# Attention slots: new key scaled on ACT, three changes of order on PE, ACT and DVE

## The chip, the core and the metric

One Trainium2 chip, one NeuronCore. Five engines take part, each with its own in-order program: PE (TensorE, matrix products and transposes into PSUM), DVE (VectorE), ACT (ScalarE), POOL (GpSimd) and SP (issues the DMAs). They wait for each other through semaphores. The metric is the device time of one execution in microseconds, lower is better; the kernel before takes 1688.88 us (median of 3 runs, 1684.33 to 1689.07).

## The reference

Four residual layers on x of shape (8, 128, 512), all fp32. The first three (a routed LoRA, a gated MLP with LoRA, a linear layer with LoRA) are not touched. The fourth is grouped attention with a paged cache; the change lies in it:

```python
def _L3_cond_ref(x, Wq, Wk, Wv, Wo, q_norm_w, k_norm_w, k_cache, v_cache, block_table, cache_seqlens):
    q = jnp.einsum('bsd,ed->bse', x, Wq).reshape(bsz, seqlen, HQ, D)     # HQ = 32
    k = jnp.einsum('bsd,ed->bse', x, Wk).reshape(bsz, seqlen, HK, D)     # HK = 8, D = 128
    v = jnp.einsum('bsd,ed->bse', x, Wv).reshape(bsz, seqlen, HK, D)
    q = _rope(_rmsnorm(q, q_norm_w), pos)
    k = _rope(_rmsnorm(k, k_norm_w), pos)
    ...
    k_all = jnp.concatenate([kc, k], axis=1)      # 512 cached keys and 128 new ones
    v_all = jnp.concatenate([vc, v], axis=1)
    ...
    scores = jnp.einsum('bqhd,bkhd->bhqk', q, k_all) * SCALE
    scores = jnp.where(valid[:, None, None, :], scores, -1e+30)
    probs = jax.nn.softmax(scores, axis=-1)
    o = jnp.einsum('bhqk,bkhd->bqhd', probs, v_all)
    return jnp.einsum('bse,de->bsd', o.reshape(bsz, seqlen, HQ * D), Wo)
```

## The kernel before

The first 507 us of the span are layers 0 to 2 and the preparation of attention; what follows is `attention`, which the change alone touches. It works in 64 units: one of 8 key heads (each with its 4 query heads) for one of 8 batch rows. The program of every engine is one loop over slots, `for u in SLOTS`, written out by hand: in slot u an engine does its share of unit u's scores, softmax and values, of unit u+1's keys, of unit u+2's query projection and of unit u-1's output projection. The order in these loops is the order on the engine; nothing reorders it. Helpers are empty for units that do not exist.

fp32 products are made of three products of a high and a low part (fp32r): `product` at L925, L926, L927. The high part is a cast on ACT, the low part a subtraction on DVE (of cached keys, cached values and weights, on POOL). So each operand passes PE, PSUM, ACT, DVE and comes back to PE. Short names used below, with the line of the kernel before:

- PE: S0 to S3 = `scores` of the four heads (6 products of 320 columns each); KV = `project_kv` of u+1, in two halves of 6 products of 256 columns; OUT = `project_out` of u-1 (12 products of 512); TP0 to TP4 = `turn_probs`, 4 transposes each (L987); Q0 to Q3 = `project_q` of u+2, 3 products each; V0 to V4 = `values`, 3 products each; TQ = `turn_queries` of u+1, 4 transposes of roped queries (L1009) and one of the new key `k_normed` (L1010). S2 needs M0 and S3 needs M1 (they share PSUM banks), TP0 needs all four N, V(c) needs PL(c), TQ needs the scaled key, S0 of the next slot needs the queries' low part.
- DVE: M0 to M3 = `masked_scores` (L1233); R0 to R3 = `inverse_sum` (L1242); N0 to N3 = `scale_probs` (L1248); `add_out` (L1263); PL0 to PL4 = `probs_lo` (L1255); `scale_keys` (L1272); `queries_lo` (L1278, L1279); OL = `output_lo` (L1285).
- ACT: E0 to E3 = `exps` (L1042); `new_keys` (L1053, L1055); `split_cache` (L1063 to L1069); PH0 to PH4 = `probs_hi` (L1078); `weights_hi` (L1097, one block of the next head's weights a slot, two in the last two slots of a head); QH = `queries_hi` (L1084, L1085); `new_queries` (L1105); `query_squares` (L1124); OH = `output_hi` (L1113).
- POOL: `rope_queries` (L1169 to L1173), `rope_keys` (L1182 to L1186), `norm_factors` (L1195, L1197: the factors by which queries and the new key are normed), then the low parts of the cache (L1203 to L1209) and of weights (L1219).

The functions that the change touches and their callers:

Of the kernel before, what the change touches and what calls it, by code (L numbers as in the profile page):

```python
# [26 lines left out]
REP = HQ // HK  # L27
# [34 lines left out]
ALU = mybir.AluOpType  # L62
ACT = mybir.ActivationFunctionType
# [705 lines left out]
def attention(nc, a, out, const, banks, acc, x_scratch, row_scratch, kv_scratch):  # L769
# [15 lines left out]
    with ExitStack() as ctx:  # L785
# [56 lines left out]
        def unit(u):  # L842
            return 0 <= u < UNITS
# [79 lines left out]
        def _(pe):  # L923
# [5 lines left out]
            def scores(u, h):  # L929
                if not unit(u):  # L930
                    return
                if h == 0:
                    pe.wait_ge(k_lo, u + 1)
                    pe.wait_ge(qt_lo, u + 1)
                elif h >= 2:
                    pe.wait_ge(masked, REP * u + h - 1)
                pair = score_pair(h)
                for n in range(2):
                    last = product(pair[:, n, :], (qT[:, 0, h, :], qT[:, 1, h, :]),
                                   [kT[:, i, n * HALF_KEYS:(n + 1) * HALF_KEYS] for i in range(2)], True, True)  # L940
                last.then_inc(s_filled, 1)

            def project_kv(u, chunks):
                if not unit(u):
                    return
                if chunks[0] == 0:
                    pe.wait_ge(q_copied, u + 1)
                wait_weights(pe, u, 4 + chunks[0] // 2)
                for c in chunks:
                    at = slice(c % 2 * 2 * DH, (c % 2 + 1) * 2 * DH)  # L950
                    last = product(KV, [xb[u % 2][:, i, c, :] for i in range(2)],
                                   [weights(u, i)[:, 4 + c // 2, at] for i in range(2)], c == 0, c == C - 1)
                if c == C - 1:
                    last.then_inc(kv_filled, 1)
# [23 lines left out]
            def turn_probs(u, c):  # L978
                if not unit(u):
                    return  # L980
                g = (KC + 1) * u + c
                if c == 0:
                    pe.wait_ge(scaled, REP * (u + 1))
                if g >= 2:
                    pe.wait_ge(pt_lo, g - 1)
                for h in range(REP):
                    last = pe.transpose(PT[g % 2][:, h * T:(h + 1) * T], probs[:, h, c * P:(c + 1) * P], ident)  # L987
                last.then_inc(pt_filled, 1)
# [12 lines left out]
            def turn_queries(u):  # L1001
                if not unit(u):
                    return
                pe.wait_ge(q_roped, u + 1)
                pe.wait_ge(k_scaled, u + 1)
                if u >= 1:
                    pe.wait_ge(masked, REP * u)
                for h in range(REP):
                    pe.transpose(QT[:, h * T:(h + 1) * T], roped[:, h, :], ident)  # L1009
                pe.transpose(KTN, k_normed[:, :], ident).then_inc(qt_filled, 1)  # L1010

            for u in SLOTS:
                scores(u, 0)
                scores(u, 1)
                project_kv(u + 1, range(0, 2))
                scores(u, 2)
                project_kv(u + 1, range(2, C))
                scores(u, 3)
                for j in range(REP):
                    project_out(u - 1, j)  # L1020
                turn_probs(u, 0)
                project_q(u + 2, 0)
                turn_probs(u, 1)
                project_q(u + 2, 1)
                values(u, 0)
                turn_probs(u, 2)
                project_q(u + 2, 2)
                values(u, 1)
                turn_probs(u, 3)
                turn_queries(u + 1)  # L1030
                values(u, 2)
                turn_probs(u, 4)
                project_q(u + 2, 3)
                values(u, 3)
                values(u, 4)

        @block.scalar
        def _(act):
# [73 lines left out]
                    act.wait_ge(out_filled, u)  # L1112
                nc.scalar.copy(oT[:, 0, :], OUT).then_inc(o_hi, 1)  # L1113

            def query_squares(u):
                if not unit(u):
                    return
                act.wait_ge(q_copied, u + 1)
                if u >= 1:
                    act.wait_ge(q_squared, u)  # L1120
                if u >= 2:
                    act.wait_ge(factors, u - 1)
                for h in range(REP):
                    last = nc.scalar.activation(squares[:, h, :], q_new[:, h, :], ACT.Square, accum_out=ss[u % 2][:, h:h + 1])  # L1124
                last.then_inc(q_squared, 1)

            for i in range(6):
                weights_hi(i)
            for u in SLOTS:
                for h in range(REP):  # L1130
                    exps(u, h)
                new_keys(u + 1)
                split_cache(u + 1)
                probs_hi(u, 0)
                probs_hi(u, 1)
                probs_hi(u, 2)
                if u == -1:
                    for i in range(6, BLOCKS):
                        weights_hi(i)
                for i in new_blocks(u):  # L1140
                    weights_hi(i)
                probs_hi(u, 3)
                queries_hi(u + 1)
                probs_hi(u, 4)
                new_queries(u + 2)
                query_squares(u + 2)
                output_hi(u)

        @block.gpsimd
        def _(pool):  # L1150
# [71 lines left out]
        def _(dve):  # L1222
# [39 lines left out]
                    dve.wait_ge(out_added, u - NB + 1)  # L1262
                nc.vector.tensor_tensor(acc[:, u % NB, :], OUT, acc[:, u % NB, :], ALU.add).then_inc(out_added, 1)  # L1263

            def scale_keys(u):
                if not unit(u):
                    return
                dve.wait_ge(factors, u + 1)
                dve.wait_ge(k_roped, u + 1)
                if u >= 1:  # L1270
                    dve.wait_ge(qt_filled, u)
                nc.vector.tensor_scalar(k_normed[:, :], roped[:, REP, :], factor[u % 2][:, 4:5], None, ALU.mult).then_inc(k_scaled, 1)  # L1272

            def queries_lo(u):
                if not unit(u):
                    return
# [12 lines left out]
            for u in SLOTS:  # L1289
                masked_scores(u, 0)  # L1290
                masked_scores(u, 1)
                inverse_sum(u, 0)
                masked_scores(u, 2)
                scale_probs(u, 0)
                inverse_sum(u, 1)
                masked_scores(u, 3)
                scale_probs(u, 1)
                inverse_sum(u, 2)
                scale_probs(u, 2)
                inverse_sum(u, 3)  # L1300
                scale_probs(u, 3)
                add_out(u - 1)
                probs_lo(u, 0)
                scale_keys(u + 1)
                probs_lo(u, 1)
                probs_lo(u, 2)
                if u == -1:
                    for i in range(6, BLOCKS):
                        first_weights_lo(i)
                probs_lo(u, 3)  # L1310
                queries_lo(u + 1)
                probs_lo(u, 4)
                output_lo(u)


_INS = ['x', 'itok_B_0_7', 'itok_B_2_6', 'itok_B_0_23', 'itok_Bx16_0_63', 'itok_B_207_1644', 'L0_cond_W', 'L0_cond_Wr', 'L0_cond_A',
# [30 lines left out]
```

## Time and profile before

| | value |
|---|---|
| runs, median (lowest to highest) | 1688.88 us (1684.33 to 1689.07) |
| the profiled execution | 1688.18 us |
| its span, first to last instruction | 1686.5 us |
| PE busy in the span | 1557.2 us, 92% |
| DVE / ACT / POOL busy | 976.0 / 874.0 / 807.6 us (58% / 52% / 48%) |
| attention, first S0 to last S0 | 1150.1 us: 63 slots, 18.25 us each |

The busy times are shares of a span with different stages in it, and the ends of PE's products are modelled. In attention a running product of 512 columns is listed with 0.39 us but the next one starts 0.23 us after it, so PE's idle time is read from starts, not from busy time.

### The profile page before, as it was taken

The page shows a single profiled execution, that of the slowest core. Times are in us where ns is not written, and L with a number is a line of the kernel's source. Part 1 is how long each engine was busy: PE and PEld are TensorE (multiplying, and loading weights), DVE is VectorE, ACT ScalarE, POOL GpSimd, SP SyncE. Part 2 cuts the span into 40 slices and gives each one's busy share as a digit, 9 for nine tenths or more (in the row PEclk, how much of TensorE's full clock was granted, in tenths as well). Part 3 has the DMA queues.
Part 4 walks back from the last instruction along what each step waited for, and adds up shares of the span by engine and source line. Part 5 has one row for each costly group of instructions (what it writes and reads, how often), then busy time and mean ns, then how long its engine had stood idle before and what let it go on. Part 6 is the DMA issues. An engine that isn't in the chain of part 4 may idle for free.

```text
span 1686.5 us, 24392 instructions
## 1 busy us (share of the span) xinstructions
PE 1557.2 (92%) x7931; PEld 1207.0 (72%) x7931; DVE 976.0 (58%) x1947; ACT 874.0 (52%) x2234; POOL 807.6 (48%) x1006
## 2 busy tenths in 40 slices
PE   7799999999538999999999999999999999999996
PEld 5546766765227877877877877877887887787784
DVE  2423233232536766766766676676676676676664
ACT  1302231220226666666666666666666666666663
POOL 5400000000356566566666666656666666666551
PEclk7799999999859999999999999999999999999999
DMA  7705556300264334334333333333333333333321
GB/s 195 196 17 163 175 175 181 106 1 0 100 237 126 93 123 116 91 118 123 91 118 116 98 116 105 110 108 108 115 96 116 113 98 117 110 104 105 91 66 51
DMA packets 193851, 189.06 MB, mean 112 GB/s; under 512 B 142346, under 2 KB 147467, under 8 KB 191683
## 3 DMA queue, kind: packets, MB, share of 16 engines
q1 hardware_dynamic: 191266, 183.99, 37.1%
q0 software_dynamic: 2464, 3.57, 0.9%
q8 instruction: 63, 1.03, 0.3%
q14 instruction: 58, 0.47, 0.1%
HBM read 176.51 MB, written 44.56 MB: 131 GB/s over the span
## 4 chain that ended last, share of the span: by engine, by line
PE 40%; POOL 12%; DVE 11%; issue 4%; ACT 2%; DMA 1%; POOLq 0%; ACTq 0%; SPq 0%
PE banks L925 13%; PE banks L927 11%; PE banks L926 11%; DVE k_normed L1272 5%; POOL factor L1197 4%; PE banks L987 3%; DVE probs L1233 3%; POOL roped L1182 3%; DVE pT L1255 2%; POOL roped L1186 2%; PE banks L1009 2%; POOL crossed L1184 1%; POOL crossed L1183 1%; ACT kv_new L1053 1%; POOL ss_eps L1195 1%
## 5 line engine op out<-in xcount | busy, mean ns | idle before, releaser
L1255 DVE TENSOR_TENSOR pT<-banks,pT 128x512 fp32r<-128x512 f32 x320 | 214.6, 686 | 158.4 <-ACT pT L1078 153.7
L1078 ACT CAST pT<-banks 128x512 fp32r<-128x512 f32 x320 | 186.8, 584 | 226.1 <-PE banks L987 226.0
L1042 ACT ACTIVATE probs<-probs,stat 128x640 f32<-128x640 f32 x256 | 211.9, 829 | 167.7 <-DVE stat L1233 167.7
L925 PE MATMUL banks<-w,xb 128*128 128x512 f32 (+1 forms) x512 | 196.9, 385 | 39.3 <-DVE w L1225 38.0
L1233 DVE CUSTOM_DVE_ANT_0 probs<-banks,row,factor 128x640 f32<-128x640 f32 x256 | 220.8, 881 | 18.2 <-PE banks L927 12.9
L987 PEld LDWEIGHTS banks<-const,probs 128*128 128x128 f32 x1280 | 154.8, 140 | 67.1 <-DVE probs L1248 31.5
L987 PE MATMUL banks<-const,probs 128*128 128x128 f32 x1280 | 195.8, 276 | 4.7 <-DVE probs L1248 3.8
L925 PE MATMUL banks<-pT,v 128*128 128x512 f32 x320 | 150.2, 470 | 35.1 <-DVE pT L1255 34.3
L1182 POOL TENSOR_TENSOR roped<-kv_new,row 128x128 f32<-128x128 f32 x64 | 51.7, 808 | 258.9 <-ACT kv_new L1053 258.9
L927 PE MATMUL banks<-w,xb 128*128 128x512 f32 (+1 forms) x512 | 175.3, 342 | 0.0
L926 PE MATMUL banks<-w,xb 128*128 128x512 f32 (+1 forms) x512 | 175.0, 342 | 0.0
L722 POOL TENSOR_SCALAR rope_w<-rope_w 128x64 f32<-128x64 f32 x1 | 0.4, 431 | 362.3 <-POOLq L467 362.3
L925 PE MATMUL banks<-kT,qT 128*128 128x320 f32 x512 | 165.1, 322 | 5.7 <-DVE qT L1279 5.3
L927 PE MATMUL banks<-kT,qT 128*128 128x320 f32 x512 | 159.0, 311 | 0.0
L926 PE MATMUL banks<-kT,qT 128*128 128x320 f32 x512 | 158.5, 309 | 0.0
L1169 POOL TENSOR_TENSOR roped<-q_new,row 128x512 f32<-128x512 f32 x64 | 84.0, 1312 | 154.2 <-ACT q_new L1105 146.8
L1248 DVE TENSOR_SCALAR probs<-probs,sums 128x640 f32<-128x640 f32 x256 | 141.9, 554 | 4.6
L925 PEld LDWEIGHTS banks<-pT,v 128*128 128x128 f32 x320 | 59.9, 187 | 111.4 <-DVE pT L1255 87.5
L925 PEld LDWEIGHTS banks<-w,xb 128*128 128x128 f32 x512 | 98.4, 192 | 41.8 <-issue 38.0
L927 PE MATMUL banks<-pT,v 128*128 128x512 f32 x320 | 126.9, 397 | 0.0
L926 PE MATMUL banks<-pT,v 128*128 128x512 f32 x320 | 126.0, 394 | 0.0
L1272 DVE TENSOR_SCALAR k_normed<-roped,factor 128x128 f32<-128x128 f32 x64 | 82.5, 1289 | 55.4 <-POOL factor L1197 55.4
(204 smaller groups left out, 3687.4 us busy)
## 6 DMA issues: line engine op xcount, KB each, us to landing
row<-row_scratch SPq DMA_DIRECT2D x64, 576.0 KB, 3.8
kv_scratch<-in_L_cond_kv_pages SPq DMA_DIRECT2D x128, 256.0 KB, 3.1
xb<-x_scratch SPq DMA_DIRECT2D x64, 512.0 KB, 4.7
w_raw<-in_L_cond_weights SPq DMA_DIRECT2D x80, 256.0 KB, 3.2
k_raw<-kv_scratch SPq DMA_DIRECT2D x64, 256.0 KB, 3.3
v_raw<-kv_scratch SPq DMA_DIRECT2D x64, 256.0 KB, 2.8
row_scratch<-rows SPq DMA_DIRECT2D x8, 576.0 KB, 3.0
x_scratch<-xs SPq DMA_DIRECT2D x8, 512.0 KB, 2.6
```

The lines of the kernel that those rows point to most:

```text
L925: pe.matmul(dst, w[0], x[0], start=start, stop=False)
L926: pe.matmul(dst, w[0], x[1], start=False, stop=False)
L927: return pe.matmul(dst, w[1], x[0], start=False, stop=stop)
L987: last = pe.transpose(PT[g % 2][:, h * T:(h + 1) * T], probs[:, h, c * P:(c + 1) * P], ident)
L1042: nc.scalar.activation(probs[:, h, :], probs[:, h, :], ACT.Exp, bias=stat[:, h:h + 1], scale=-1.0, accum_out=sums[:, 0, h:h + 1]).then_inc ...
L1078: nc.scalar.copy(pT[g % 2][:, 0, :], PT[g % 2]).then_inc(pt_hi, 1)
L1169: nc.gpsimd.tensor_tensor(roped[:, 0:REP, :], q_new[:, :, :], whole(0), ALU.mult)
L1182: nc.gpsimd.tensor_tensor(roped[:, REP, :], k, tab[:, DH:2 * DH], ALU.mult)
L1233: nc.vector.tensor_tensor_reduce(out=probs[:, h, :].rearrange("p (n k) -> p n k", n=2), in0=score_pair(h), in1=row[u % 2][:, 4 * DH:ROW].r ...
L1248: nc.vector.tensor_scalar(probs[:, h, :], probs[:, h, :], sums[:, 1, h:h + 1], None, ALU.mult).then_inc(scaled, 1)
L1255: nc.vector.tensor_tensor(pT[g % 2][:, 1, :], PT[g % 2], pT[g % 2][:, 0, :].bitcast(fp32), ALU.subtract).then_inc(pt_lo, 1)
L1272: nc.vector.tensor_scalar(k_normed[:, :], roped[:, REP, :], factor[u % 2][:, 4:5], None, ALU.mult).then_inc(k_scaled, 1)
```

## The change

Four things, all in the order or the place of work in a slot; no work is added or removed.

1. `scale_keys` leaves DVE (behind PL0) for ACT, behind PH2, as an activation Copy with the factor as scale.
2. On PE, S3 now stands ahead of the second half of KV, so the four scores follow with one half of KV between them.
3. On PE, TQ moves from behind TP3 to behind TP4; QH on ACT and `queries_lo` on DVE move behind PH4 and PL4 in the same way.
4. OL moves from the end of DVE's slot u to behind M1 of slot u+1; R and N stand in another order there. On ACT, OH goes between the second and the third square of `query_squares`.

```diff
 @block.tensor
                 scores(u, 2)
+                scores(u, 3)
                 project_kv(u + 1, range(2, C))
-                scores(u, 3)
 ...
                 turn_probs(u, 3)
-                turn_queries(u + 1)
                 values(u, 2)
                 turn_probs(u, 4)
+                turn_queries(u + 1)
                 project_q(u + 2, 3)
 @block.scalar
+            def scale_keys(u):
+                if not unit(u):
+                    return
+                act.wait_ge(factors, u + 1)
+                act.wait_ge(k_roped, u + 1)
+                if u >= 1:
+                    act.wait_ge(qt_filled, u)
+                nc.scalar.activation(k_normed[:, :], roped[:, REP, :], ACT.Copy, scale=factor[u % 2][:, 4:5]).then_inc(k_scaled, 1)
 ...
                 probs_hi(u, 2)
+                scale_keys(u + 1)
 ...
                 probs_hi(u, 3)
+                probs_hi(u, 4)
                 queries_hi(u + 1)
-                probs_hi(u, 4)
                 new_queries(u + 2)
-                query_squares(u + 2)
+                query_squares(u + 2, range(0, 2))
                 output_hi(u)
+                query_squares(u + 2, range(2, REP))
 @block.vector
-            def scale_keys(u):
 ...
-                nc.vector.tensor_scalar(k_normed[:, :], roped[:, REP, :], factor[u % 2][:, 4:5], None, ALU.mult).then_inc(k_scaled, 1)
 ...
                 masked_scores(u, 1)
+                output_lo(u - 1)
+                masked_scores(u, 2)
                 inverse_sum(u, 0)
-                masked_scores(u, 2)
+                masked_scores(u, 3)
                 scale_probs(u, 0)
                 inverse_sum(u, 1)
-                masked_scores(u, 3)
+                inverse_sum(u, 2)
                 scale_probs(u, 1)
-                inverse_sum(u, 2)
                 scale_probs(u, 2)
                 inverse_sum(u, 3)
                 scale_probs(u, 3)
                 add_out(u - 1)
                 probs_lo(u, 0)
-                scale_keys(u + 1)
                 probs_lo(u, 1)
 ...
                 probs_lo(u, 3)
+                probs_lo(u, 4)
                 queries_lo(u + 1)
-                probs_lo(u, 4)
-                output_lo(u)
```

DVE from `add_out` to M1 of the next slot, before (L1263 add_out, L1255 PL, L1272 scale_keys, L1278 and L1279 queries_lo, L1285 OL, L1233 M):

```order
L1263 TENSOR_TENSOR acc<-banks,acc 128x512
L1255 TENSOR_TENSOR pT<-banks,pT 128x512
L1272 TENSOR_SCALAR k_normed<-roped,factor 128x128
L1255 TENSOR_TENSOR pT<-banks,pT 128x512 x3
L1278 TENSOR_TENSOR kT<-banks,kT 128x128
L1279 TENSOR_TENSOR qT<-banks,qT 128x512
L1255 TENSOR_TENSOR pT<-banks,pT 128x512
L1285 TENSOR_TENSOR oT<-banks,oT 128x512
L1233 ISA probs,stat<-banks,row,factor 128x640
```

There the key's scaling stands among the PL, and PL4 behind `queries_lo`. The same stretch after the change (L1276 add_out, L1268 PL, L1282 and L1283 queries_lo, L1246 M, L1289 OL, L1255 R, L1261 N):

```order
L1276 TENSOR_TENSOR acc<-banks,acc 128x512
L1268 TENSOR_TENSOR pT<-banks,pT 128x512 x5
L1282 TENSOR_TENSOR kT<-banks,kT 128x128
L1283 TENSOR_TENSOR qT<-banks,qT 128x512
L1246 ISA probs,stat<-banks,row,factor 128x640
L1246 ISA stat 128x1
L1246 ISA probs,stat<-banks,row,factor 128x640
L1246 ISA stat 128x1
L1289 TENSOR_TENSOR oT<-banks,oT 128x512
```

The five PL now follow each other without the key's scaling among them, and OL stands behind two M instead of ahead of them.

ACT from PH0 to OH, before (L1078 PH, L1097 a weight block, L1084 and L1085 QH, L1105 new_queries, L1124 squares, L1113 OH):

```order
L1078 CAST pT<-banks 128x512 x3
L1097 CAST w<-w_raw 128x512
L1078 CAST pT<-banks 128x512
L1084 CAST kT<-banks 128x128
L1085 CAST qT<-banks 128x512
L1078 CAST pT<-banks 128x512
L1105 COPY q_new<-banks 128x512
L1124 ACTIVATE squares,ss<-q_new 128x128 x4
L1113 CAST oT<-banks 128x512
```

There QH stands ahead of the last PH. The same stretch after (L1122 is scale_keys, L1134 the squares):

```order
L1078 CAST pT<-banks 128x512 x3
L1122 ACTIVATE k_normed<-roped,factor 128x128
L1097 CAST w<-w_raw 128x512
L1078 CAST pT<-banks 128x512 x2
L1084 CAST kT<-banks 128x128
L1085 CAST qT<-banks 128x512
L1105 COPY q_new<-banks 128x512
L1134 ACTIVATE squares,ss<-q_new 128x128 x2
L1113 CAST oT<-banks 128x512
```

The key's scaling now stands between PH2 and the weight block, ahead of PH3, and QH behind PH4.

PE from TP3 to Q3 after the change (L987 TP3 and TP4, L925 to L927 V2 and then Q3, L1009 and L1010 TQ); before, the two TQ rows stood right behind the first row:

```order
L987 MATMUL banks<-const,probs 128x128 x4
L925 MATMUL banks<-pT,v 128x512
L926 MATMUL banks<-pT,v 128x512
L927 MATMUL banks<-pT,v 128x512
L987 MATMUL banks<-const,probs 128x128 x4
L1009 MATMUL banks<-const,roped 128x128 x4
L1010 MATMUL banks<-const,k_normed 128x128
L925 MATMUL banks<-w,xb 128x512
```

TQ now comes one V and one TP later.

## Rows read from the trace of the kernel before

**Rows 1.** Busy time, first S0 to last S0: us, busy (count) by engine, clock, DMA.

```profile
507.20:1657.30 1150.10, 1112.74 (x6277) 913.34 (x6278) 795.64 (x1636) 751.24 (x2020) 729.95 (x889) 1.00 0.37 106
```

**Rows 2.** Waits of the whole span: who <- for whom, total us, times, longest.

```profile
PEld banks L925 <- DVE pT L1255: 87.5, 127, 1.4
```

**Rows 3.** Timeline of PE, one slot: start, us, engine, operation [idle before <-releaser].

```profile
910.44 0.31 PE L925 MATMUL banks<-kT,qT 128*128 128x320 f32 x1
...
912.91 0.41 PE L925 MATMUL banks<-kT,qT 128*128 128x320 f32 x1
...
918.01 0.39 PE L927 MATMUL banks<-w,oT 128*128 128x512 f32 x1
918.40 0.66 PE L987 MATMUL banks<-const,probs 128*128 128x128 f32 x4
...
920.79 0.47 PE L925 MATMUL banks<-pT,v 128*128 128x512 f32 x1
...
922.25 0.39 PE L926 MATMUL banks<-w,xb 128*128 128x512 f32 x1
922.48 0.40 PE L927 MATMUL banks<-w,xb 128*128 128x512 f32 x1
923.35 0.50 PE L925 MATMUL banks<-pT,v 128*128 128x512 f32 x1 [0.47 <-DVE pT L1255]
...
924.59 0.60 PE L1009 MATMUL banks<-const,roped 128*128 128x128 f32 x4
...
927.43 0.40 PE L927 MATMUL banks<-pT,v 128*128 128x512 f32 x1
927.84 0.51 PE L925 MATMUL banks<-pT,v 128*128 128x512 f32 x1
...
928.65 0.31 PE L925 MATMUL banks<-kT,qT 128*128 128x320 f32 x1
```

**Rows 4.** Timeline of DVE, the same slot.

```profile
911.36 0.69 DVE L1285 TENSOR_TENSOR oT<-banks,oT 128x512 fp32r<-128x512 f32 x1 [1.79 <-ACT oT L1113]
911.96 0.87 DVE L1233 CUSTOM_DVE_ANT_0 probs<-banks,row,factor 128x640 f32<-128x640 f32 x1
...
915.67 0.88 DVE L1233 CUSTOM_DVE_ANT_0 probs<-banks,row,factor 128x640 f32<-128x640 f32 x1 [0.16 <-PE banks L927]
...
917.79 0.55 DVE L1248 TENSOR_SCALAR probs<-probs,sums 128x640 f32<-128x640 f32 x1
...
921.41 1.28 DVE L1272 TENSOR_SCALAR k_normed<-roped,factor 128x128 f32<-128x128 f32 x1 [0.76 <-POOL factor L1197]
922.62 1.27 DVE L1255 TENSOR_TENSOR pT<-banks,pT 128x512 fp32r<-128x512 f32 x2
...
926.34 0.68 DVE L1279 TENSOR_TENSOR qT<-banks,qT 128x512 fp32r<-128x512 f32 x1
```

**Rows 5.** Timeline of ACT, the same slot.

```profile
917.43 0.35 ACT L1053 COPY kv_new<-banks 128x256 f32<-128x256 f32 x1
...
920.24 0.59 ACT L1078 CAST pT<-banks 128x512 fp32r<-128x512 f32 x1 [0.31 <-PE banks L987]
922.22 0.59 ACT L1078 CAST pT<-banks 128x512 fp32r<-128x512 f32 x1 [1.39 <-PE banks L987]
...
925.50 0.59 ACT L1085 CAST qT<-banks 128x512 fp32r<-128x512 f32 x1
```

**Rows 6.** Timeline of POOL, the same slot.

```profile
917.85 0.81 POOL L1182 TENSOR_TENSOR roped<-kv_new,row 128x128 f32<-128x128 f32 x1 [4.13 <-ACT kv_new L1053]
...
921.35 1.26 POOL L1203 TENSOR_TENSOR kT<-k_raw,kT 128x512 fp32r<-128x512 f32 x1
```

**Rows 7.** Timeline of the first slot: N0 beside the end of rope_queries.

```profile
512.64 1.29 POOL L1173 TENSOR_TENSOR roped<-roped,crossed 128x512 f32<-128x512 f32 x1
...
512.95 1.33 DVE L1248 TENSOR_SCALAR probs<-probs,sums 128x640 f32<-128x640 f32 x1
```

**Rows 8.** Groups by line, ACT: operation xcount | busy us, mean ns | idle before.

```profile
L1069 ACT CAST v<-kv_new 128x128 fp32r<-128x128 f32 x64 | 18.8, 294 | 0.0
```

More of the change, by code:

```diff
@@ L1113, in output_hi, with query_squares @@
                 nc.scalar.copy(oT[:, 0, :], OUT).then_inc(o_hi, 1)
-            def query_squares(u):
+            def scale_keys(u):
                 if not unit(u):
                     return
-                act.wait_ge(q_copied, u + 1)
+                act.wait_ge(factors, u + 1)
+                act.wait_ge(k_roped, u + 1)
                 if u >= 1:
[L1120 to L1123, printed above, removed]
+                    act.wait_ge(qt_filled, u)
+                nc.scalar.activation(k_normed[:, :], roped[:, REP, :], ACT.Copy, scale=factor[u % 2][:, 4:5]).then_inc(k_scaled, 1)
+            def query_squares(u, heads):
+                if not unit(u):
+                    return
+                if heads[0] == 0:
+                    act.wait_ge(q_copied, u + 1)
+                    if u >= 1:
+                        act.wait_ge(q_squared, u)
+                    if u >= 2:
+                        act.wait_ge(factors, u - 1)
+                for h in heads:
                     last = nc.scalar.activation(squares[:, h, :], q_new[:, h, :], ACT.Square, accum_out=ss[u % 2][:, h:h + 1])
-                last.then_inc(q_squared, 1)
+                if heads[-1] == REP - 1:
+                    last.then_inc(q_squared, 1)
             for i in range(6):
@@ L1263, in add_out @@
                 nc.vector.tensor_tensor(acc[:, u % NB, :], OUT, acc[:, u % NB, :], ALU.add).then_inc(out_added, 1)
-            def scale_keys(u):
[L1266 to L1271, printed above, removed]
-                nc.vector.tensor_scalar(k_normed[:, :], roped[:, REP, :], factor[u % 2][:, 4:5], None, ALU.mult).then_inc(k_scaled, 1)
             def queries_lo(u):
```

## The prediction

> **What bounds the kernel now.** I read the stretch of attention first, then the list of waits, then one slot of the timeline, engine by engine. From the first S0 to the last, 63 slots take 1150.1 us at a granted clock of 1.00 of full speed, with PE busy 97% of it and DVE, ACT and POOL between 63% and 69% [rows 1]. So PE is the engine that must be fed, and the clock has nothing to give. PE's busy time hides small holes, so I read starts. The slot that I take begins with S0 at 910.44 and the next S0 is at 928.65: 18.21 us [rows 3]. A running product of 512 columns takes 0.23 us from start to start (922.25 to 922.48). Against that pace four places are late [rows 3]:
> - V1: the product ahead of it starts at 922.48, V1 could follow at 922.71 and starts at 923.35, 0.64 late; and its first product is listed with 0.50 instead of 0.39, another 0.11 for a weight load that nothing covers. Together 0.75.
> - V4: 927.43 + 0.23 = 927.66 against 927.84, and again 0.51: 0.18 + 0.11 = 0.29 (the 0.11 taken over from V1).
> - TP0: 918.01 + 0.23 = 918.24 against 918.40: 0.16.
> - The first products of S2 (0.41 against 0.31) and V0 (0.47 against 0.39) show 0.10 and 0.08.
>
> The list of waits says how often: weight loads of V waited 127 times for a PL, that is twice a slot [rows 2]. So the slot shown is the usual one.
>
> Who makes V1 late is seen on DVE. PL1 could start when PH1 is done, at 920.24 + 0.59 = 920.83 [rows 5]. But `scale_keys` stands ahead of it: DVE waits 0.76 for the factors, then the instruction takes 1.28, and PL1 starts at 922.62 [rows 4]. PL2, listed with it, ends at 923.89. So PL1 is 1.8 us late, and V1 behind it. The 1.28 is no work: ACT's 128x128 cast takes 294 ns [rows 8]. Beside the scaling stands POOL's L1203, from 921.35 to 922.61 [rows 6], and the scaling ends 0.08 after it, at 922.69. A DVE instruction that reads and writes SBUF waits there for POOL's to end. The Trainium skill (SBUF — State Buffer, Who interferes with whom) says why: DVE in a two-port mode and GpSimd take a shared port pair as an exclusive lock, whoever issues first keeps it for the whole instruction. The trace agrees, with those 0.08 us.
>
> **The change part by part.** I count from S0 of a slot, so 910.44 is 0.
>
> *The scaling on ACT.* It leaves DVE, so PL1 follows PH1 and V1 does not wait: 0.75 a slot. PL0 to PL4 then find DVE free. On ACT I take 0.29 [rows 8], with 0.29 and 1.28 as ends, the latter if ACT had to wait like DVE. Its place is behind PH2, which ended at 12.37 (922.22 + 0.59) [rows 5]. The added wait is for the factors; behind it on ACT are the weight block, PH3, PH4 and QH. The factors are ready just ahead of L1203, at 10.9 [rows 6]; the chain that makes them starts with `new_keys` at 6.99 [rows 5], which gets earlier (below), so they come at about 10.2. PH2 can't end before about 12. The cover is over 1.5 us, and the price of the wait is nothing. PH3 may be delayed by 0.1 to 0.3 in the two slots of eight with two weight blocks, but V3 is far behind TP3 (V2, TP4, TQ, Q3), so that costs nothing either.
>
> The Trainium skill (ScalarE: Activation LUTs, Rules for kernel authors) speaks against this part: multiply on VectorE, not on ScalarE. By that rule nothing is gained here and the time stays at 1688 (the third rival).
>
> The rows don't bear that out: the instruction held DVE for 1.28 [rows 4], and ACT does a copy of that shape in 0.29 [rows 8].
>
> *S3 ahead of KV's second half.* That half is 6 products of 256 columns, 6 x 0.23 / 2 = 0.69 by the pace. S3 ends 0.69 earlier, KV that much later. KV's copy `new_keys` waits behind E3 on ACT anyway, so nobody waits for KV. Before, M3 started at 915.67, 5.23 after S0, and it waited for S3 (0.16 idle ahead of it) [rows 4]. It can now start at about 4.5.
>
> *OL behind M1.* Before, OL at 911.36 and M0 at 911.96 [rows 4]: M0 was held by OL, so S2, which needs M0, was late by its 0.10. That goes. OL now costs its 0.60 between M1 and M2. M2 waits for S2's end at about 3.5 and M1 ends at about 2.8, so the 0.60 is covered. OUT, which needs OL, starts at about 5. If that cover were gone, the price would be 0.6 on the way to TP0.
>
> *N0 and R1 behind M3.* From M3 to the end of N3 were 918.34 - 915.67 = 2.67 [rows 4]. Now N0 and R1 lie there as well. From M3 to N3's start, 2.12, were M3, N1, R2, N2, R3; with 0.8 for M3 an N and an R take 0.66. So N3 ends at 4.52 + 2.67 + 0.66 = 7.85 against 7.90 before. Two gains on DVE are given back here. PE, without S2's 0.10, is through with OUT at 7.70 (before 7.80). TP0 waits 0.15 to 0.25, against 0.16. I take 0.19: a loss of 0.03.
>
> *TQ behind TP4.* V3 and V4 no longer stand behind `queries_lo`: PL4 goes ahead of it. V4's 0.29 goes. What is late next is S0. From TQ's start to QH's end were 926.09 - 924.59 = 1.50 [rows 3, 5], then `queries_lo` to 927.02 [rows 4], 2.43 in all. Between TQ and the next S0 lie now TQ itself (0.60 is listed for four of its transposes; I take 0.55 until the next product starts) and Q3, V3, V4 (nine products, 2.07): 2.62. The cover is 0.19, less what the semaphore takes. The price is between 0 and 0.15; I take 0.03. If ACT is late with PH4, this is where it shows at once.
>
> *OH among the squares* moves OH ahead; nobody waits for the last two squares until the factors, 8 us later. Nothing.
>
> V0's 0.08 goes because PL0 comes earlier: `split_cache` on ACT, ahead of PH0, starts 0.7 earlier with M3.
>
> *The sum.* Gone: 0.75 + 0.29 + 0.10 + 0.08 = 1.22. Given back: 0.03 + 0.03. Left 1.16 a slot, so a slot of 17.05, times 63 = 73 us. Prologue and the last unit, where the loop has no such overlap, I count at nothing. The profiled execution takes 1688.2 (0.7 under the median of the runs), so 1688.2 - 73 = **1615 us**.
>
> **The rivals.**
> - *S0 becomes the late one.* QH behind PH4, squares and `new_queries` behind it: if ACT or DVE is 0.4 late there, S0 pays 0.4 a slot, 25 us: 1640. For it speaks the small cover (0.19), against it that ACT stands idle ahead of PH2 (1.39) [rows 5].
> - *N3 meets rope_keys.* POOL's L1182 started at 917.85, 0.06 behind N3, and took 0.81 [rows 4, 6]: it waited for N3. Now N2 starts 0.8 + 2 x 0.66 = 2.12 after M3 and L1182 again 2.18 after it, so N2 goes first, POOL follows, and N3 finds POOL at work. By the small delays I expect under 0.1. If POOL wins at N2 and again at N3, TP0 is later by up to 0.46 + 0.3: 1645 to 1660.
> - *The wait only moves*: the slot stays 18.2 because another chain is as long, or ACT's scaling is as slow: 1688. Against it, the loop through V1 is the only one that shows idle time of over 0.3 on PE.
> - *Slower: rope_queries under the N.* In the first slot N0 started beside POOL's L1173 and took 1.33, ending 0.35 after it [rows 7], instead of 0.55. Were `rope_queries`, four instructions, to lie under N0 to N3 in every slot, two or more N would pay 0.78 each, 1.6 against 1.16 gained: 28 us slower, 1716. It decides when `rope_queries` ends later than N0's start. Before, POOL was through with it 4.13 ahead of L1182, at 913.72 or 3.3 after S0 [rows 6]; with the queries' copy behind QH I put that at 3.7, and N0 at 4.5 + 0.8 = 5.3, so it needs a further 1.6 of delay. The Trainium skill's page on SBUF (same section) would have every such meeting block in full; the first slot agrees.
>
> **How the numbers follow.** Forecast (TP0 and S0 as counted, 1602 to 1626) 0.62; S0 late 0.16; N3 blocked 0.10; still better, with TP0's wait gone too (1688 - 63 x 1.43 = 1598) 0.04; unchanged 0.04; slower 0.04. Measurement can tell about 0.3%, 5 us. Faster is the sum of the first four, 0.92; within 0.3% 0.04; slower 0.04. The range reaches from 1600 to 1642: the forecast, nearly all of S0 late, and a part of N3 blocked.
>
> **What would show it.** A period of 16.9 to 17.2 between two S0. The wait of V's weight loads for PL, 127 times before, nearly gone. `k_normed` on ACT with about 0.3 us and no idle time ahead of it. PL1 right behind PH1. TP0's first transpose some 0.2 behind the pace, waiting for N3. Little or no idle time ahead of S0. The prediction is wrong if TP0 or S0 wait by more than 0.4, or if ACT idles for the factors and PH3 comes late.

## The result, and the profile after

| | before | after |
|---|---|---|
| runs, median (lowest to highest) | 1688.97 us (1684.33 to 1693.05, 4 runs) | 1591.11 us (1589.75 to 1592.77, 4 runs) |
| after / before, 95% interval | | 0.9422 [0.9395, 0.9449] |
| span of the profiled execution | 1686.5 us | 1590.7 us |
| first S0 to last S0, 63 slots | 1150.1 us | 1055.0 us |
| one slot of the timeline, S0 to S0 | 18.21 us | 16.70 us |

The kernel became 5.8% faster, 98 us, where 73 were forecast; 1591 lies below the range. The 63 slots give 95.1 of the 95.8 us by which the span shrank, 1.51 a slot against a forecast of 1.16.

The same stretch as in [rows 1], in the kernel after (from, to, length; then busy time and count of PE, weight loads, DVE, ACT, POOL; clock; DMA):

```profile
506.50:1561.50 1055.00, 1050.96 (x6276) 918.71 (x6276) 713.19 (x1573) 776.84 (x2083) 736.32 (x889) 1.00 0.39 115
```

PE is busy 99.6% of it (97% before). The count of its instructions is the same but for one: the holes went, not work. Its idle time fell by only 33 us (37.4 to 4.0); the other 62 us had been listed as busy, since first products behind a wait were listed longer and modelled ends hide short gaps. DVE has 63 instructions and 82 us less (795.64 to 713.19), of which 63 scalings of 1.28 make 81; ACT has 26 us more (751.24 to 776.84), 63 of 0.41.

From the list of waits (engine, tile and line, releaser: us in total, times, longest), one more row of the kernel before:

```profile
PE banks L925 <- DVE pT L1255: 34.3, 67, 1.3
```

The kernel after:

```profile
PEld banks L987 <- DVE probs L1261: 16.8, 64, 2.7
PE banks L925 <- DVE pT L1268: 3.5, 6, 1.1
PEld banks L925 <- DVE pT L1268: 2.8, 4, 1.1
```

The weight loads of V waited for a PL 127 times and 87.5 us [rows 2], now 4 times and 2.8 us; its products 67 times and 34.3 us, now 6 times and 3.5 us. TP0's weight loads still wait for N3 in all 64 units, 16.8 us together, but beside OUT's last products: TP0 itself is on time, as the rows below show. Slot 910.52 to 927.22 of PE answers to [rows 3] (start, us, operation):

```profile
910.52 0.33 PE L925 MATMUL banks<-kT,qT 128*128 128x320 f32 x1
...
913.01 0.31 PE L925 MATMUL banks<-kT,qT 128*128 128x320 f32 x1
...
914.62 0.31 PE L927 MATMUL banks<-kT,qT 128*128 128x320 f32 x1
...
918.00 0.39 PE L927 MATMUL banks<-w,oT 128*128 128x512 f32 x1
918.22 0.61 PE L987 MATMUL banks<-const,probs 128*128 128x128 f32 x4
...
920.27 0.40 PE L927 MATMUL banks<-w,xb 128*128 128x512 f32 x1
920.50 0.39 PE L925 MATMUL banks<-pT,v 128*128 128x512 f32 x1
...
922.11 0.40 PE L927 MATMUL banks<-w,xb 128*128 128x512 f32 x1
922.34 0.40 PE L925 MATMUL banks<-pT,v 128*128 128x512 f32 x1
...
926.30 0.39 PE L927 MATMUL banks<-pT,v 128*128 128x512 f32 x1
926.53 0.39 PE L925 MATMUL banks<-pT,v 128*128 128x512 f32 x1
...
926.99 0.40 PE L927 MATMUL banks<-pT,v 128*128 128x512 f32 x1
927.22 0.33 PE L925 MATMUL banks<-kT,qT 128*128 128x320 f32 x1
```

Each pair is a product and the group behind it: TP0 0.22 behind OUT, V0, V1 and V4 0.23 behind their neighbours, the next S0 0.23 behind V4's last product. S2 is listed with 0.31 (0.41 before), V1 and V4 with 0.39 to 0.40 (0.50 and 0.51), TP0 with 0.61 (0.66). Only S0 still pays a little: its first product is listed with 0.33 (0.31 before), and the next one starts about 0.02 later than it did.

### The profile page after: what moved, and what is told of

It reads as the page before. It is cut to its first block, busy times and chain, and to the rows that moved or that the text cites. A ratio compares the mean times of both kernels' runs of the same rounds, so it can differ in the third digit from the quotient of the medians.

```text
span 1590.7 us, 24392 instructions
## 1 busy us (share of the span) xinstructions
PE 1495.1 (94%) x7931; PEld 1212.5 (76%) x7931; DVE 891.9 (56%) x1883; ACT 899.9 (57%) x2298; POOL 814.0 (51%) x1006
## 4 chain that ended last, share of the span: by engine, by line
PE 66%; DVE 1%; DMA 1%; ACT 0%; POOL 0%; issue 0%; SPq 0%; POOLq 0%; DVEq 0%
PE banks L925 19%; PE banks L927 18%; PE banks L926 18%; PE banks L987 9%; PE banks L1009 2%; DMA w_raw<-in_L_cond_weights 1%; PE banks L1010 0%; DVE probs L1246 0%; DVE pT L1268 0%; DVE probs L1261 0%; ACT pT L1078 0%; DVE w L1238 0%; ACT w L1097 0%; POOL roped L1182 0%; DVE oT L1289 0%
## 5 line engine op out<-in xcount | busy, mean ns | idle before, releaser
L1268 DVE TENSOR_TENSOR pT<-banks,pT 128x512 fp32r<-128x512 f32 x320 | 221.3, 692 | 228.6 <-ACT pT L1078 228.6
L1078 ACT CAST pT<-banks 128x512 fp32r<-128x512 f32 x320 | 187.8, 587 | 186.8 <-PE banks L987 178.8
L1246 DVE CUSTOM_DVE_ANT_0 probs<-banks,row,factor 128x640 f32<-128x640 f32 x256 | 221.2, 883 | 95.8 <-PE banks L927 92.3
L925 PE MATMUL banks<-w,xb 128*128 128x512 f32 (+1 forms) x512 | 196.6, 384 | 40.0 <-DVE w L1238 38.0
L987 PE MATMUL banks<-const,probs 128*128 128x128 f32 x1280 | 192.4, 273 | 3.1 <-DVE probs L1261 3.1
L987 PEld LDWEIGHTS banks<-const,probs 128*128 128x128 f32 x1280 | 154.4, 140 | 51.4 <-DVE probs L1261 16.8
L927 PE MATMUL banks<-w,xb 128*128 128x512 f32 (+1 forms) x512 | 174.9, 342 | 0.0
L925 PE MATMUL banks<-kT,qT 128*128 128x320 f32 x512 | 160.6, 314 | 5.0 <-DVE qT L1283 4.7
L927 PE MATMUL banks<-kT,qT 128*128 128x320 f32 x512 | 158.9, 310 | 0.0
L1261 DVE TENSOR_SCALAR probs<-probs,sums 128x640 f32<-128x640 f32 x256 | 136.4, 554 | 2.3
L1195 POOL TENSOR_TENSOR roped<-kv_new,row 128x128 f32<-128x128 f32 x64 | 39.5, 617 | 190.7 <-ACT kv_new L1053 190.7
L925 PE MATMUL banks<-pT,v 128*128 128x512 f32 x320 | 132.0, 413 | 3.5 <-DVE pT L1268 3.5
L925 PEld LDWEIGHTS banks<-w,xb 128*128 128x128 f32 x512 | 98.1, 192 | 42.2 <-issue 37.9
L927 PE MATMUL banks<-pT,v 128*128 128x512 f32 x320 | 126.8, 396 | 0.0
L926 PE MATMUL banks<-pT,v 128*128 128x512 f32 x320 | 125.5, 392 | 0.0
L925 PEld LDWEIGHTS banks<-kT,qT 128*128 128x128 f32 x512 | 96.6, 189 | 17.8 <-issue 17.4
L927 PEld LDWEIGHTS banks<-w,xb 128*128 128x128 f32 x512 | 97.7, 191 | 11.5
```

Of the source, the lines that this page charges most:

```text
L925: pe.matmul(dst, w[0], x[0], start=start, stop=False)
L926: pe.matmul(dst, w[0], x[1], start=False, stop=False)
L927: return pe.matmul(dst, w[1], x[0], start=False, stop=stop)
L1078: nc.scalar.copy(pT[g % 2][:, 0, :], PT[g % 2]).then_inc(pt_hi, 1)
L1195: nc.gpsimd.tensor_tensor(roped[:, REP, :], k, tab[:, DH:2 * DH], ALU.mult)
L1246: nc.vector.tensor_tensor_reduce(out=probs[:, h, :].rearrange("p (n k) -> p n k", n=2), in0=score_pair(h), in1=row[u % 2][:, 4 * DH:ROW].r ...
```

## The experiments

**1. The scaling's move alone.** The kernel before, with `scale_keys` on ACT behind PH2 and nothing else:

```diff
 @block.scalar
                 probs_hi(u, 2)
+                scale_keys(u + 1)
 @block.vector
                 probs_lo(u, 0)
-                scale_keys(u + 1)
                 probs_lo(u, 1)
```

> The kernel before, with the new key's scaling on ACT behind PH2 and nothing else changed. Theory (the scaling on DVE held PL1, and with it V1): V1's 0.75 us a slot go, the 0.29 at V4, the waits at TP0, S2 and V0 stay: 1688 - 63 x 0.75 = 1641. Rival (the wait only moves to another chain of the same length): 1688 stays. Second rival (the scaling carries nearly the whole gain of the change): 1600 or less.

Measured: 1638.2 us, 0.9707 [0.969, 0.9724] of the time before (the ratio with its 95% interval, here and below), a slot of 17.46: 0.75 less, to the hundredth what V1 was counted at. DVE and ACT there:

```profile
1064.86 0.69 DVE L1265 TENSOR_TENSOR pT<-banks,pT 128x512 fp32r<-128x512 f32 x1 [0.20 <-ACT pT L1078]
```

```profile
1066.70 0.40 ACT L1122 ACTIVATE k_normed<-roped,factor 128x128 f32<-128x128 f32 x1
```

PL1 now waits for ACT's PH1 alone, and the scaling takes 0.40. V4's wait stays: 65 times in its list of waits. The third rival, that the wait only moves, has fallen.

**2. Was the 1.28 a wait for POOL?** The kernel before, with the scaling still on DVE; on POOL the short low part of the new value (128x128) goes ahead of the long one of the cached keys (128x512), and its wait for `v_hi` with it:

```diff
                 pool.wait_ge(k_hi, u + 1)
+                nc.gpsimd.tensor_tensor(v[u % 2][:, 1, KC, :], kv_new[:, 1, :], ..., ALU.subtract)
                 nc.gpsimd.tensor_tensor(kT[:, 1, 0:L]..., ALU.subtract).then_inc(k_lo, 1)
 ...
-                nc.gpsimd.tensor_tensor(v[u % 2][:, 1, KC, :], kv_new[:, 1, :], ..., ALU.subtract).then_inc(v_lo, 1)
```

> The kernel before, scaling still on DVE; on POOL only the order behind the factors is changed: the 128x128 low part of the new values (0.48 us) goes ahead of the 128x512 low part of the cached keys (1.27 us). Theory (the 1.28 us of the scaling are the wait for POOL's instruction that started just ahead of it): the scaling takes about 0.5 us, PL1 starts 0.8 us earlier, V1's wait of 0.64 us goes, and the time falls to 1640 to 1650. Rival (the scaling takes 1.28 us by itself on DVE): it stays at 1.28 us and the time at 1688.

Measured: 1641.53 us, 0.9726 [0.9703, 0.9749], a slot of 17.48. DVE and POOL of this kernel:

```profile
1060.42 0.48 DVE L1272 TENSOR_SCALAR k_normed<-roped,factor 128x128 f32<-128x128 f32 x1 [0.76 <-POOL factor L1197]
```

```profile
1060.36 0.46 POOL L1204 TENSOR_TENSOR v<-kv_new,v 128x128 fp32r<-128x128 f32 x1
```

The same instruction on the same engine takes 0.48 instead of 1.28 [rows 4], and again ends 0.08 behind POOL's (1060.90 against 1060.82). So most of the 1.28 was waiting, and it lasted as long as the POOL instruction beside it. The order of two POOL instructions is worth 0.73 a slot, nearly the 0.75 of the move to ACT.

**3. Each part undone, in the kernel after.** The scaling back on DVE behind PL0 (the reverse of the diff of 1):

> The changed kernel with the scaling put back on DVE behind PL0, all else as changed. Theory: the factors come 0.7 us earlier than in the kernel before since S3 stands ahead, so DVE waits for them until about 10.2 us after S0, then behind POOL until 11.5, PL1 ends at 12.2, and V1, which could start at 11.8, is late by 0.45 plus 0.11: 1591 + 63 x 0.56 = 1626. Rival (the earlier S3 alone would have freed V1): 1591. Second rival (without the scaling's move nothing is gained): 1660 or more.

Measured: 1621.44 us, 0.9608 [0.9591, 0.9626], a slot of 17.19. DVE and PE show the old chain, shorter, since the factors come earlier:

```profile
1055.08 1.28 DVE L1275 TENSOR_SCALAR k_normed<-roped,factor 128x128 f32<-128x128 f32 x1 [0.58 <-POOL factor L1200]
```

```profile
1056.43 0.40 PE L927 MATMUL banks<-w,xb 128*128 128x512 f32 x1
1057.02 0.51 PE L925 MATMUL banks<-pT,v 128*128 128x512 f32 x1 [0.19 <-DVE pT L1258]
```

V1 starts 0.59 behind the product ahead of it, 0.36 behind the pace, and its first product shows 0.51: 0.47 in all.

The second half of KV back between S2 and S3:

```diff
                 scores(u, 2)
-                scores(u, 3)
                 project_kv(u + 1, range(2, C))
+                scores(u, 3)
```

> The changed kernel with the second half of KV put back between S2 and S3. Theory (S3 sets M3 and with it N3): M3 starts 0.69 us later, at 5.15 us after S0, N3 ends at 8.3 instead of 7.6, and TP0, which could start at 7.7, waits 0.65 us with its restart: 1591 + 63 x 0.65 = 1632. Rival (DVE sets M3, through OL between M1 and M2): M3 and the time stay, 1591.

Measured: 1635.81 us, 0.9686 [0.9668, 0.9704], a slot of 17.40. The list of waits and PE:

```profile
PE banks L987 <- DVE probs L1261: 34.5, 64, 3.2
```

```profile
1059.77 0.65 PE L987 MATMUL banks<-const,probs 128*128 128x128 f32 x4 [0.49 <-DVE probs L1261]
```

N3 ends 8.31 after S0, and TP0 waits for it in every slot: the largest price of the parts.

TQ, QH and `queries_lo` back ahead of the last TP, PH and PL:

```diff
                 turn_probs(u, 3)
+                turn_queries(u + 1)
                 values(u, 2)
                 turn_probs(u, 4)
-                turn_queries(u + 1)
```

> The changed kernel with TQ back behind TP3, and QH and the low parts of the queries ahead of PH4 and PL4 on ACT and DVE. Theory (PL4 behind the queries' low part made V4 late): the 0.29 us at V4 come back, 1591 + 63 x 0.29 = 1609. Rival (V4 was late because the whole chain behind V1 was late, and is not now): 1591.

Measured: 1608.76 us, 0.9526 [0.9509, 0.9544], a slot of 16.98. On DVE PL4 stands behind `queries_lo` again, and on PE V4 is late:

```profile
1050.84 0.68 DVE L1283 TENSOR_TENSOR qT<-banks,qT 128x512 fp32r<-128x512 f32 x1
1051.59 0.69 DVE L1268 TENSOR_TENSOR pT<-banks,pT 128x512 fp32r<-128x512 f32 x1
```

```profile
1051.92 0.40 PE L927 MATMUL banks<-pT,v 128*128 128x512 f32 x1
1052.34 0.50 PE L925 MATMUL banks<-pT,v 128*128 128x512 f32 x1
```

V4 starts 0.19 behind the pace and its first product shows 0.50: 0.30 in all, against 0.29 before. The slot grew by 0.28, since S0's 0.02 went: `queries_lo` ends 1.6 ahead of S0 there.

OL back at the end of the slot:

```diff
                 masked_scores(u, 1)
-                output_lo(u - 1)
                 masked_scores(u, 2)
 ...
                 queries_lo(u + 1)
+                output_lo(u)
```

> The changed kernel with OL back at the end of DVE's slot, ahead of M0. Theory: M0 starts about 0.3 us later, S2 pays the 0.10 us again, M2 and M3 hardly move since S2 sets M2: 1591 + 63 x 0.10 = 1597. Rival (OL between M1 and M2 costs as much as it saves): 1591. Second rival (DVE waits for ACT's OH at the end of the slot and M0 to M3 all move by 0.4): TP0 waits 0.4, 1615.

Measured: 1593.6 us, 0.9442 [0.9421, 0.9462], a slot of 16.70: no difference from the kernel after. M0 starts 1.43 after S0 (1.21 after, 1.52 before), and S2 is not late there. So where OL stands is worth nothing here. That OH, which now goes out earlier among the squares, releases OL early enough is my reading (OL starts 0.82 after S0 there, 0.92 in [rows 4]); it was not tried by itself.

**4. Why TP0 no longer waits.** The forecast had N3 end 7.85 after S0; it ends at 7.60 (DVE's rows below), ahead of PE, which is ready at 7.70. The theory: a reciprocal R costs much only when its own N, which waits for R's semaphore, stands right behind it, and the new order has R1 and R2 in a row. Taking them apart should bring TP0's wait back:

```diff
                 inverse_sum(u, 1)
-                inverse_sum(u, 2)
                 scale_probs(u, 1)
+                inverse_sum(u, 2)
                 scale_probs(u, 2)
```

> The changed kernel with R1 and R2 apart again on DVE: M3, N0, R1, N1, R2, N2, R3, N3. Theory (the two R behind one another are what made N3 earlier than I had worked out): N3 ends 0.1 to 0.2 us later, at 7.7 to 7.8 us after S0, TP0 waits about 0.1 to 0.2 us with a restart of 0.05: 1598 to 1604. Rival (the order of R does not matter, N3 came earlier since M3 did): N3 within 0.03 us of the changed kernel's, 1591.

Measured: 1604.29 us, 0.9505 [0.9488, 0.9521], a slot of 16.91. DVE in the kernel after, from the last two M on:

```profile
914.89 0.16 DVE L1255 RECIPROCAL sums<-sums 128x1 f32<-128x1 f32 x1
914.97 0.88 DVE L1246 CUSTOM_DVE_ANT_0 probs<-banks,row,factor 128x640 f32<-128x640 f32 x1
...
915.77 0.55 DVE L1261 TENSOR_SCALAR probs<-probs,sums 128x640 f32<-128x640 f32 x1
916.24 0.22 DVE L1255 RECIPROCAL sums<-sums 128x1 f32<-128x1 f32 x2
916.43 1.02 DVE L1261 TENSOR_SCALAR probs<-probs,sums 128x640 f32<-128x640 f32 x2
917.37 0.15 DVE L1255 RECIPROCAL sums<-sums 128x1 f32<-128x1 f32 x1
917.56 0.56 DVE L1261 TENSOR_SCALAR probs<-probs,sums 128x640 f32<-128x640 f32 x1
```

From R to the next instruction: 0.08 where that is M3 (914.89 to 914.97), 0.19 where it is its own N (917.37 to 917.56), and 0.19 for R1 and R2 together (916.24 to 916.43). That the cost is the wait for R, and not the kind of instruction behind it, was not tried by itself. The pair speaks for the wait: an N follows it too, and at 0.08 from R1 to R2 (an estimate, from R0 to M3) and 0.19 from R2 to N1 it would take 0.27. With R1 and R2 apart, DVE and PE of the experiment read:

```profile
1037.80 0.16 DVE L1255 RECIPROCAL sums<-sums 128x1 f32<-128x1 f32 x1
1037.99 0.55 DVE L1261 TENSOR_SCALAR probs<-probs,sums 128x640 f32<-128x640 f32 x1
```

```profile
1039.56 0.39 PE L927 MATMUL banks<-w,oT 128*128 128x512 f32 x1
1039.94 0.66 PE L987 MATMUL banks<-const,probs 128*128 128x128 f32 x4
```

N3 ends at 7.82, TP0 starts 0.38 behind OUT's last product instead of 0.22 and shows 0.66 again. One line's place is worth 13 us: in this order the pair of reciprocals is what lets N3 end before PE is ready for TP0.

**5. Is it the order on DVE, or only the earlier S3?** The kernel after with DVE's order of M, R, N and OL as it was before:

```diff
                 masked_scores(u, 1)
-                output_lo(u - 1)
-                masked_scores(u, 2)
                 inverse_sum(u, 0)
-                masked_scores(u, 3)
+                masked_scores(u, 2)
                 scale_probs(u, 0)
                 inverse_sum(u, 1)
-                inverse_sum(u, 2)
+                masked_scores(u, 3)
                 scale_probs(u, 1)
+                inverse_sum(u, 2)
                 scale_probs(u, 2)
 ...
+                output_lo(u)
```

> The changed kernel with the whole order of DVE's M, R, N and OL as in the kernel before (OL at the slot's end, N0 and R1 ahead of M3); the scaling stays on ACT, PE and ACT as changed. Theory (with the earlier S3, M3 is held by DVE's own order, not by PE): M3 starts at 5.0 us after S0 instead of 4.45, N3 ends at 7.70 instead of 7.60, TP0 pays 0.1: 1591 + 63 x 0.1 = 1597. Rival (the order on DVE carries the gain at TP0): N3 ends at 7.9 or later and TP0 waits 0.2 to 0.3: 1605 to 1610. Second rival (it does not matter at all): 1591.

Measured: 1596.34 us, 0.9477 [0.9453, 0.9501], a slot of 16.83. The sum came as expected, but from another place. N3 ends at 7.56 there and TP0 does not wait; M3, E3 and with them `new_keys` and `split_cache` are later, PL0 starts at 9.17 (8.97 after), and V0 is late. DVE and PE:

```profile
1031.24 0.86 DVE L1246 CUSTOM_DVE_ANT_0 probs<-banks,row,factor 128x640 f32<-128x640 f32 x1
...
1035.51 0.69 DVE L1268 TENSOR_TENSOR pT<-banks,pT 128x512 fp32r<-128x512 f32 x1 [0.58 <-ACT pT L1078]
```

```profile
1036.09 0.40 PE L927 MATMUL banks<-w,xb 128*128 128x512 f32 x1
1036.35 0.47 PE L925 MATMUL banks<-pT,v 128*128 128x512 f32 x1
```

So with the earlier S3, TP0's wait is gone with the old order on DVE as well as with the new. What the new order adds is V0, some 0.12 a slot.

**6. The price of the slower rival.** POOL made to wait for M1 ahead of `rope_queries`, so that its four instructions lie under the N:

```diff
                 pool.wait_ge(q_copied, u + 1)
+                if u >= 1:
+                    pool.wait_ge(masked, REP * (u - 1) + 2)
```

> The changed kernel with one added wait on POOL: the roping of queries starts only when M1 of the slot is done (2.9 us after S0 instead of before S0), so that its four instructions (1.32, 0.75, 0.75, 1.30 us) lie under N0 to N3. It prices the slower rival, which the run with the weight blocks could not do. Theory (an N beside a POOL instruction waits for its end): two of the four N last 0.2 to 1.3 us longer, N3 ends 1.2 to 1.5 us later, TP0 waits as long: 1591 + 63 x 1.3 = 1673. Rival (the ports hardly meet, or DVE goes first each time): 1591 to 1600.

Measured: 1685.55 us, 0.999 [0.9977, 1.0002], a slot of 18.22: the whole gain is gone. DVE and POOL:

```profile
1003.09 0.88 DVE L1263 TENSOR_SCALAR probs<-probs,sums 128x640 f32<-128x640 f32 x1
1003.89 0.21 DVE L1257 RECIPROCAL sums<-sums 128x1 f32<-128x1 f32 x2
1004.07 2.07 DVE L1263 TENSOR_SCALAR probs<-probs,sums 128x640 f32<-128x640 f32 x2
...
1006.25 0.70 DVE L1263 TENSOR_SCALAR probs<-probs,sums 128x640 f32<-128x640 f32 x1
```

```profile
1002.86 0.76 POOL L1186 TENSOR_TENSOR crossed<-q_new,row 128x256 f32<-128x256 f32 x1
1003.70 1.42 POOL L1188 TENSOR_TENSOR roped<-roped,crossed 128x512 f32<-128x512 f32 x1
1005.07 0.72 POOL L1197 TENSOR_TENSOR roped<-kv_new,row 128x128 f32<-128x128 f32 x1
```

The four N take 0.33 + 1.05 + 0.14 = 1.52 longer than in the kernel after (0.55, 1.02, 0.56), which is what the slot grew by. The two N in a row end at 1006.14, 0.35 behind L1197's end (1005.79), as N0 did in [rows 7]. In the kernel after `rope_queries` ends 3.6 after S0 and N0 starts at 5.25 (915.77 - 910.52), so the two are 1.6 apart.

**7. Three attempts at more.** `weights_lo` on POOL moved from the end of slot u to the start of slot u+1:

> The changed kernel with POOL's low parts of the weight blocks moved from the end of slot u to ahead of the queries' roping of slot u+1, so that the roping ends 1.3 us later (2.5 in two slots of eight) and lies under N0 and N1. It prices the slower rival. Theory (an N beside a POOL instruction waits for its end): N0 and perhaps N1 last up to 1.3 us instead of 0.55, N3 is 0.5 to 1.5 us later, TP0 waits for it: 1620 to 1680. Rival (the meeting costs nothing that PE sees): 1591.

Measured: 1589.91 us, 0.9416 [0.9399, 0.9433], a slot of 16.70. The end of one slot and the start of the next are the same place in POOL's order, so the edit moved nothing. It is a repeat of the kernel after, and what it was to test was not tested.

The first queries' casts and low parts ahead of the last of the ten first weight blocks, in the slot before the first S0:

> The changed kernel with one thing more, ahead of the first slot only: the casts and low parts of the first queries go ahead of the last of the first head's ten weight blocks on ACT and DVE, which waits for its load. In the changed kernel the first S0 waits 4.7 us for those low parts. Theory: most of that wait goes, 1587 to 1588. Rival (the last block is late for the first output projection, or the first S0 waits for something else): 1591.

Measured: 1589.79 us, 0.9427 [0.9414, 0.944]. The first S0 starts at 505.19 instead of 506.52; 1 to 2 us can't be told from nothing by these runs: in other kernels, whose edits leave the start alone, it lies between 501.39 (experiment 5) and 507.94 (KV's half back, in 3).

The blocks 6 to 8 behind the first queries, and block 9 in slot 0:

> The changed kernel with the first head's last weight blocks (6 to 8) behind the casts, low parts and squares of the first queries on ACT and DVE, and block 9 in the first slot behind PH2 and PL2. Only the start of attention changes. Theory (the first S0 waits for DVE's three blocks): S0 starts about 2 us earlier than with only the last block moved (505.2), no later wait grows, 1586 to 1588. Rival (the blocks are then late for the loads behind them or for the first exponentials): the first slot gets as much longer, 1589 to 1592.

Measured: 1592.27 us, 0.9442 [0.9428, 0.9456]. The first S0 starts 7 us earlier, at 499.54 (some of which may be that same scatter), but slot 0 then takes 22.93 instead of 19.88, and the time is the same within what can be told. No version measured is faster than the kernel after by more than the runs can tell.

## Why the prediction was wrong in size

The direction, the bound and the chain through V1 hold; the size does not. Per slot, in us:

| term | forecast | measured |
|---|---|---|
| V1 (scaling off DVE) | 0.75 | 0.75 (experiment 1) |
| V4 (TQ behind TP4) | 0.29 | 0.30 (experiment 3) |
| S2 | 0.10 | 0.10 (listed 0.31, was 0.41) |
| V0 | 0.08 | about 0.14 |
| TP0 | -0.03 | 0.16 + 0.05 |
| S0 | -0.03 | -0.02 |
| sum | 1.16 | 1.48, of 1.51 between the slots; the rest lies in hundredths over the slot |

**The step that failed is "N0 and R1 behind M3"**: it says that two gains on DVE are given back there, that N3 ends at 7.85 and that TP0 goes on waiting some 0.2. N3 ended at 7.60, and TP0's whole wait went, with the 0.05 by which its first transposes were listed longer. That step is 0.24 of the 0.35 by which the slot was misjudged, 15 us of the 63 slots. Two numbers of it were off:
- The 0.66 for "an N and an R" was taken from a stretch where each R had its own N right behind it, 0.47 + 0.19, and was then used for an N whose R stands in a pair. R1 and R2 together took 0.19: 0.19 too much. Experiment 4 takes just this away and gets TP0's wait back.
- M3 started 4.45 after S0 instead of 4.52, since S3 ended by 914.93 and DVE was free: 0.07.

Together 0.26, against 7.85 - 7.60 = 0.25. Experiment 5 adds that the reasoning was also wrong in kind: with the order of before N3 ends at 7.56, so the new order gives back 0.04, not two gains. The forecast stood 0.15 on the wrong side of PE's 7.70; a difference of that size on DVE decided 15 us. The case was among the rivals, as "still better, with TP0's wait gone too", with a chance of 0.04; at 1598 it stood below the range's own end of 1600, and still 7 us above the time measured.

**V0 was mis-sized.** Only the longer first product was counted, 0.08. V0 also started 0.06 late in the kernel before, 0.29 behind the product ahead of it and not 0.23; the method used for V1 and V4, both parts, was not used there. PL0 comes earlier for the reason given, `split_cache` behind E3; experiment 5 puts a late E3 back and V0 is late again.

**S0 was bounded from 0 to 0.15, taken at 0.03, and is about 0.02**: `queries_lo` ends at 927.02 (926.34 + 0.68), 0.20 ahead of S0's turn, and S0's first product is listed 0.02 longer.

**OL behind M1 was right in size and wrong in cause**: S2's 0.10 went, but not by this edit. With OL put back (experiment 3) S2 is not late and the slot is the same. Its cover, between M1 and M2, held: OL at 2.82, M2 at 3.56.

**The scaling on ACT** took 0.41 where 0.29 was taken, within the ends given, and no V waited for it (922.32, right behind PH2, without idle time ahead of it). It ran beside a long POOL instruction and was not held as it was on DVE:

```profile
916.72 0.35 ACT L1053 COPY kv_new<-banks 128x256 f32<-128x256 f32 x1
...
922.32 0.41 ACT L1122 ACTIVATE k_normed<-roped,factor 128x128 f32<-128x128 f32 x1
```

```profile
921.94 1.31 POOL L1220 TENSOR_TENSOR v<-v_raw,v 128x512 fp32r<-128x512 f32 x1
```

`new_keys` starts 6.20 after S0, 6.99 before, as the cover required. The Trainium skill (ScalarE: Activation LUTs, What ACT_TABLE_LOAD costs) gives 186 ns + 0.833 ns an element for an ACTIVATE with immediate scale and bias, and some 93 ns more for a scale read per partition; for 128 elements that is an estimate of 386 ns. The trace agrees to 25 ns, with 400 to 410. The Trainium skill's rule to multiply on VectorE and not on ScalarE (ScalarE: Activation LUTs, Rules for kernel authors) does not decide here: the multiply took 1.28 on VectorE beside POOL's long instruction and 0.48 beside its short one, against 0.41 on ScalarE.

**The rivals.** S0 late: not seen. N3 meets `rope_keys`: they do meet, and POOL pays. L1196 starts at 917.74, under N3 (917.56 to 918.12), and takes 0.57, while the same shape at L1197 takes 0.32; N3 keeps its 0.56. (L1195 is listed 0.21 into N3 without N3 being longer for it; spans on POOL are rough, and an order within 0.2 us can't be read from them.)

```profile
917.15 0.62 POOL L1195 TENSOR_TENSOR roped<-kv_new,row 128x128 f32<-128x128 f32 x1 [3.03 <-ACT kv_new L1053]
917.74 0.57 POOL L1196 TENSOR_TENSOR crossed<-kv_new,row 128x64 f32<-128x64 f32 x1
918.26 0.32 POOL L1197 TENSOR_TENSOR crossed<-kv_new,row 128x64 f32<-128x64 f32 x1
```

The Trainium skill (SBUF — State Buffer, Who interferes with whom) has the first to issue keep the shared ports for its whole instruction. Here and in experiments 2 and 6 the trace agrees: the later one ends late, whichever engine it is on. The slower rival did not happen; made to happen (experiment 6), it cost 1.52 where 1.6 was taken, though spread as 0.33, 1.05 and 0.14 over four N and not as 0.78 on each of two.

The parts undone one by one cost 30 (scaling), 45 (S3), 18 (TQ), 0 (OL) and 13 us (R1 and R2), 106 together where all of them bring 98. That the two come near does not make the parts independent: S3 and the pair of R both act on TP0, and the scaling's move, worth 30 us in the kernel after, is worth 49 in the kernel before (experiment 1).

## What to carry to other kernels

Where an engine is busy for longer than its instruction needs, look at what stands beside it before moving work: here the order of two POOL instructions was worth nearly as much as the move to another engine. A cost per instruction taken from one order need not hold in another where something else stands behind it. A short instruction and the one that waits for its result are better kept apart by another, as R1 and N1 were here for 13 us. When a forecast puts the end of a chain within 0.2 us of the moment at which its consumer is ready, either side can come true, and the range must hold the case in which the wait is gone.

## What was not expected of the hardware

- A DVE reciprocal of 128x1 costs 0.08 us ahead of an instruction that doesn't need it, 0.19 ahead of the one that waits for it, and two in a row 0.19 together.
- A late start costs PE more than the lateness: the first product of a V was listed 0.11 longer after a wait (0.50 or 0.51 against 0.39), 0.08 at V0, and TP0's transposes 0.05. The starts bear it out: 0.34 from V4's first product to its second with TQ back behind TP3 (1052.34 to 1052.68), 0.22 in the kernel after (926.53 to 926.75).
- ACT's scaling (128x128, SBUF to SBUF) took 0.40 to 0.41 beside a running POOL instruction, where DVE's took 1.28.
- An N (128x640, SBUF to SBUF) started beside a running POOL instruction took 0.88, or 2.07 for two, instead of 0.55 and 1.02; one that had started first kept 0.56, and POOL's took 0.57 instead of 0.32.
